# A Mamba and mixture-of-experts block: two more scan states summed by rows on VectorE, small steps moved to ScalarE and GpSimd, a reordered first block with 82 identity matmuls

**Profile.** How to read it: one execution, slowest core, us unless ns; L and a number is a source line. 1 busy time by engine, 2 the same in 40 slices (tenths; PEclk the granted TensorE clock), 3 DMA queues, 4 the chain that set the end, 5 groups by cost and what they waited for, 6 DMA issues and landing times.

```text
span 1365.7 us, 26543 instructions
## 1 busy us (share of the span) xinstructions
PE 1312.0 (96%) x9314; PEld 1233.5 (90%) x9314; DVE 1242.2 (91%) x1644; ACT 1193.1 (87%) x1990; POOL 1243.7 (91%) x625
## 2 busy tenths in 40 slices
PE   2599999999999999999999999999999999999998
PEld 2589999999999999999999999999999999999987
DVE  4598989999899999999999899999989999998987
ACT  3889899889889988999899989989998999988984
POOL 2789999999989999999999999999999999999996
PEclk9899999999999999999999999999999999999999
DMA  6544344534434544444444434434443444434442
GB/s 167 153 133 122 118 130 126 129 115 128 128 113 127 140 121 122 127 119 122 124 125 129 123 114 123 144 115 129 121 124 115 130 131 127 121 119 118 124 133 70
DMA packets 184533, 170.76 MB, mean 125 GB/s; under 512 B 42672, under 2 KB 167632, under 8 KB 184400
## 3 DMA queue, kind: packets, MB, share of 16 engines
q1 hardware_dynamic: 150608, 121.86, 30.7%
q10 hardware_dynamic: 33792, 47.20, 12.1%
HBM read 163.72 MB, written 5.24 MB: 124 GB/s over the span
## 4 chain that ended last, share of the span: by engine, by line
PE 53%; DVE 16%; POOL 12%; ACT 9%; issue 9%; ACTq 1%; SPq 0%; DMA 0%; DVEq 0%; POOLq 0%
PE pair_ps L849 22%; PE out_ps L967 12%; PE front_ps L849 7%; POOL state L468 6%; DVE state L750 5%; PE turn_ps L929 5%; PE out_ps L977 3%; ACT decay L546 3%; DVE acc L757 3%; POOL state L477 3%; POOL moe L483 2%; DVE u L767 2%; ACT L546 2%; DVE dt L738 2%; DVE moe L774 1%
## 5 line engine op out<-in xcount | busy, mean ns | idle before, releaser
L750 DVE TENSOR_TENSOR_SCAN state<-decay,state 128x512 f32<-128x512 f32 x512 | 615.0, 1213 | 70.6 <-ACT decay L546 67.4
L468 POOL TENSOR_TENSOR state<-du,b_rep 128x1024 f32<-128x1024 f32 x256 | 639.2, 2505 | 29.0 <-DVE u L767 28.9
L546 ACT ACTIVATE decay<-dt,neg_a 128x255 f32<-128x255 f32 x1024 | 437.2, 467 | 39.6 <-DVE state L750 27.2
L967 PE MATMUL out_ps<-w_down,moe 128*128 128x256 f32 x1536 | 353.0, 379 | 0.1
L483 POOL TENSOR_TENSOR moe<-moe,rw_rep 128x512 f32<-128x512 f32 x192 | 285.9, 1492 | 45.8 <-DVE moe L774 36.5
L967 PEld LDWEIGHTS out_ps<-w_down,moe 128*128 128x128 f32 x1536 | 283.1, 190 | 34.6 <-issue 0.5
L849 PE MATMUL pair_ps<-xnT_hi,w_up_hi 128*128 128x256 f32 x768 | 228.7, 298 | 8.9 <-ACT moe L554 8.7
L477 POOL TENSOR_TENSOR state<-state,c_rep 128x1024 f32<-128x1024 f32 x96 | 228.6, 2382 | 2.7 <-DVE state L750 2.7
L546 ACT ACT_TABLE_LOAD x176 | 225.8, 1283 | 3.1
L849 PE MATMUL pair_ps<-xnT_hi,w_gate_hi 128*128 128x256 f32 x768 | 223.2, 291 | 0.6 <-DVE moe L774 0.5
L849 PE MATMUL pair_ps<-xnT_hi,w_up_lo 128*128 128x256 f32 x768 | 217.6, 283 | 0.0
(11 more groups left out here) (112 smaller groups left out, 2055.2 us busy)
## 6 DMA issues: line engine op xcount, KB each, us to landing
w_down<-in_L_ffn_w_down_dram SPq DMA_DIRECT2D x384, 128.0 KB, 2.6
b_rep<-b_dram ACTq DMA_DIRECT2D x128, 256.0 KB, 3.4
rw_rep<-rw_dram SPq DMA_DIRECT2D x256, 96.0 KB, 2.6
rw_rep<-rw_dram SPq DMA_DIRECT2D x256, 64.0 KB, 2.7
c_rep<-b_dram ACTq DMA_DIRECT2D x96, 128.0 KB, 3.1
rw_rep<-rw_dram SPq DMA_DIRECT2D x256, 32.0 KB, 2.5
x_in<-L_attn_input_states_dram SPq DMA_DIRECT2D x16, 256.0 KB, 3.5
res<-L_attn_input_states_dram SPq DMA_DIRECT2D x16, 256.0 KB, 4.1
```

Source lines behind the costliest of these rows:

```text
L468: pool.tensor_tensor(state[:, n % STATES, :, :], du2[:, q, :, :], b_rep[:, n // BCH % 2, n % BCH, :][:, None, :].broadcast_to([P, ET, T]), ...
L546: last = act.activation(decay[:, h, j, 1:T], dt[:, q, e, 1:T], ACT.Exp, scale=neg_a[:, e, n:n + 1])
L750: dve.tensor_tensor_scan(x, decay[:, h, :, :].rearrange("p e t -> p (e t)"), x, 0.0, ALU.mult, ALU.add).then_inc(scanned, 1)
L967: last = pe.matmul(out_ps[:, c, :], moe[:, p % RING, j, c * P:(c + 1) * P], w_down[:, p % RING, j, :], start=(p == 0 and j == 0 and c == 0 ...
```

**Timings so far.**

- median of 3 runs: 1366.85 us (1365.02 to 1368.0)
- the profiled execution: 1367.53 us, span 1365.7 us
- PE (TensorE) busy: 1312.0 us, 96%
- DVE (VectorE) busy: 1242.2 us, 91%
- ACT (ScalarE) busy: 1193.1 us, 87%
- POOL (GpSimd) busy: 1243.7 us, 91%
- chain that ended last: PE 53%, DVE 16%, POOL 12%, ACT 9%, issue 9%

**Task.**

```python
def _L0_attn_ref(input_states, W_in, conv_kernel, conv_bias, W_x, W_dt, b_dt, W_out, A_log, D):
    ...
    proj = jnp.einsum('blh,he->bel', input_states, W_in)
    hidden, gate = jnp.split(proj, 2, axis=1)
    x = lax.conv_general_dilated(hidden, conv_kernel, window_strides=(1,), padding=((K - 1, K - 1),), feature_group_count=E)[..., :l]
    hidden = jax.nn.silu(x + conv_bias[None, :, None])
    hs_ble = hidden.transpose(0, 2, 1)
    ssm_p = jnp.einsum('ble,ed->bld', hs_ble, W_x)
    dt, Bm, Cm = jnp.split(ssm_p, [TR, TR + N], axis=-1)
    dts = jax.nn.softplus(jnp.einsum('blr,re->ble', dt, W_dt) + b_dt)
    A = -jnp.exp(A_log.astype(jnp.float32))
    dA = jnp.exp(dts[..., None] * A[None, None])
    dBu = dts[..., None] * Bm[:, :, None, :] * hs_ble[..., None]
    # per token: state = dA * state + dBu; y = sum over the 16 states of state * C
    ...
    y = (scan_out + hidden * D[None, :, None]) * jax.nn.silu(gate)
    return jnp.einsum('bel,eh->blh', y, W_out)

def _L0_ffn_ref(hidden_states, router_w, w_gate, w_up, w_down):
    ...
    probs = jax.nn.softmax(logits.astype(jnp.float32), axis=-1)
    rw, sel = jax.lax.top_k(probs, K)
    rw = rw / jnp.sum(rw, axis=-1, keepdims=True)
    def body(acc, operand):
        e, wg, wu, wd = operand
        w_e = jnp.sum(jnp.where(sel == e, rw, jnp.zeros_like(rw)), axis=-1)
        h = jax.nn.silu(x @ wg) * (x @ wu)
        return (acc + h @ wd * w_e[:, None], None)
    ...

def reference(...):
    xn = _layernorm(x, axis=-1)
    x = x + _L0_attn_ref(xn, ...) + _L0_ffn_ref(xn, ...)
```

**Change tried.** States 5 and 9 leave the transposed group: VectorE scans them into the PSUM bank of their decays (`scan`), multiplies each half there with the row of C (`row_product`) and adds it to u (`add_half`), and the exponentials of the next state wait for that addition. The normalisation becomes scale and shift on ScalarE, with the shift worked out on GpSimd; the selection of the router is a subtraction on GpSimd and a scaled copy on ScalarE (`share`). In the first block the front uses three banks, W_in comes in one half first, and the router is its own chain. All slot lists now have three forms: first block, middle blocks, last block. Before certain slots of the first block TensorE issues 4 to 50 matmuls of the identity with itself into `out_ps`, 82 in all, whose result is not used.

```diff
-    BY_ROW = [n for n in range(NS) if n in ((2, 4, 6, 8, 10, 12))]
...
+    BY_ROW = [n for n in range(NS) if n in ((2, 4, 5, 6, 8, 9, 10, 12))]
...
-    FRONT = ["xnT", "hid0", "hid1", "logits", "weightsT", "low", "lowT", "dt0", "dt1"]
...
-    BY_SCALAR = [name for name in FRONT if name not in ("xnT", "logits")]
...
+    FRONT = ["xnT", "hid0", "hid1", "low", "lowT", "dt0", "dt1"]
+    ROUTER = ["logits", "weightsT"]
+    BY_SCALAR = FRONT[1:]
...
-    UNIT_AT = [0, 1, 5, 19, 21, 24, 37, 39, 45, 53, 55, 57, 59, 65, 65, 83, 83, 84, 106, 109, 109, 115, 122, 122]
...
+    UNIT_AT = [[-48, -22, -8, 3, 22, 27, 27, 36, 37, 47, 51, 63, 63, 66, 72, 81, 81, 87, 96, 102, 108, 113, 113, 115],
+               [-3, -2, 4, 23, 26, 30, 30, 35, 36, 42, 45, 49, 49, 52, 55, 81, 85, 95, 101, 104, 108, 108, 114, 115],
+               [-7, 0, 14, 37, 38, 46, 51, 57, 65, 65, 66, 69, 71, 71, 77, 89, 105, 110, 134, 139, 139, 165, 185, 186]]
...
+    C_LOAD_AT = [[-11, 7, 26, 43, 44, 62, 69, 86], [-10, -10, 26, 40, 41, 61, 70, 80], [-22, -22, 31, 43, 57, 63, 82, 92]]
+    ROWS_BY_VECTOR = [n for n in BY_ROW if n in ((5, 9))]
+    ROW_SUMS = sorted(BY_ROW, key=lambda n: n if n in ROWS_BY_VECTOR else n + ROW_LAG)
+    PAIRS_BY_VECTOR = [p for p in range(PAIRS) if p in (())]
+
+
+    WARM_AT = [[-119, 4], [-59, 15], [1, 50], [14, 7], [24, 6]]
...
-        splits = [(w_in[0][:, k, :], w_in[1][:, k, :], w_in_d[k * P:(k + 1) * P, :]) for k in range(HT)]
+        w_in_rows = w_in_d.rearrange("(k p) e -> p k e", p=P)
+        splits = [(w_in[0][:, :, 0:E], w_in[1][:, :, 0:E], w_in_rows[:, :, 0:E])]
...
+        GATE_SPLIT = 1 + (WGROUPS - 1) * 2 * HT
+        splits.insert(GATE_SPLIT, (w_in[0][:, :, E:2 * E], w_in[1][:, :, E:2 * E], w_in_rows[:, :, E:2 * E]))
...
+        def front_bank(i, name):
+
+            if i == 0 and name in ("hid1", "lowT", "dt1"):
+                return turn_ps[:, 0, :].rearrange("p (j t) -> p j t", j=2)
+            if i == 0 and name in ROUTER:
+                return turn_ps[:, 1, :].rearrange("p (j t) -> p j t", j=2)
+            return front_ps
+
+        def weights_rows(i):
+
+            return acc[0:X, 1, 0:T] if i == 0 else rwT
+
...
+        def row_half(i, n, h):
+
+            return (i * len(ROWS_BY_VECTOR) + ROWS_BY_VECTOR.index(n)) * 2 + h + 1
+
+        def wait_summed(eng, i, k, h=1):
+
+            if k < 0:
+                eng.wait_ge(skip_ready, i + 1)
+            elif ROW_SUMS[k] in ROWS_BY_VECTOR:
+                eng.wait_ge(row_summed, row_half(i, ROW_SUMS[k], h))
+            else:
+                eng.wait_ge(row_added, row_at(i, ROW_SUMS[k]))
+
+        def row_multiplied(eng, i, n, h=1):
+
+            if n in ROWS_BY_VECTOR:
+                eng.wait_ge(row_ready[1], row_half(i, n, h))
+            else:
+                of = [k for k in BY_ROW if k not in ROWS_BY_VECTOR]
+                eng.wait_ge(row_ready[0], i * len(of) + of.index(n) + 1)
 
...
+                pool.tensor_tensor(minus_mean[:, :], moments[:, :, 0], minus_one[:, :], ALU.mult).then_inc(mean_ready, 1)
                 pool.wait_ge(var_ready, i + 1)
                 pool.tensor_tensor(rstd[:, :], var_eps[:, :], minus_half[:, :], ALU.pow).then_inc(rstd_ready, 1)
+                pool.wait_ge(mean_ready, i + 1)
+                pool.wait_ge(rstd_ready, i + 1)
+                pool.tensor_tensor(shift[:, :], minus_mean[:, :], rstd[:, :], ALU.mult).then_inc(shift_ready, 1)
+
+            def select(i):
+                pool.wait_ge(rw_step, 2 * i + 1)
+                pool.tensor_tensor(rest[:, :, :], expl[:, :, :], rest[:, :, :], ALU.subtract).then_inc(selected, 1)
...
-                    if before in BY_ROW:
+                    if before in ROWS_BY_VECTOR:
+                        pool.wait_ge(scanned, half_at(at, before, 1))
+                    elif before in BY_ROW:
...
                     act.wait_ge(dt_ready, i + 1)
-                if not (isinstance(i, int) and i == 0 and n == 0):
-                    act.wait_ge(scanned, half_at(i, n - 1, h))
+                before, of = (n - 1) % NS, i if n > 0 else i - 1
+                if before in ROWS_BY_VECTOR and of >= 0:
+                    act.wait_ge(row_summed, row_half(of, before, h))
+                    act.activation(decay[:, h, 1, 0:1], dt[:, q, 2 * h, 0:1], ACT.Copy, scale=0.0)
+                elif of >= 0:
+                    act.wait_ge(scanned, half_at(of, before, h))
                 for j in range(2):
                     e = 2 * h + j
...
+            def share(i):
+
+                act.wait_ge(rw_step, 2 * i + 2)
+                act.wait_ge(selected, i + 1)
+                if i > 0:
+                    act.wait_ge(weights_filled, i)
+                for c in range(TT):
+                    last = act.activation(rw[:, c, :], rest[:, c, :], ACT.Copy, scale=inv[:, c:c + 1])
+                last.then_inc(rw_ready, 1)
+
+            def normed(i):
+                act.wait_ge(shift_ready, i + 1)
+                for c in range(TT):
+                    last = act.activation(x_in[:, c, :], x_in[:, c, :], ACT.Identity, bias=shift[:, c:c + 1], scale=rstd[:, c:c + 1])
+                last.then_inc(xn_ready, 1)
+
+            def store_weights(i, q):
+                act.wait_ge(weights_filled, i + 1)
+                act.activation(weights_rows(i), front_bank(i, "weightsT")[0:X, 0, :], ACT.Copy).then_inc(weights_read, 1)
+                act.wait_ge(weights_read, i + 1)
+                act.dma_start(rw_dram[q, :, :], weights_rows(i)).then_inc(rw_stored, 16)
...
-            def normed(i):
-                dve.wait_ge(rstd_ready, i + 1)
-                for c in range(TT):
-                    last = dve.tensor_scalar(x_in[:, c, :], x_in[:, c, :], moments[:, c, 0:1], rstd[:, c:c + 1],
-                                             ALU.subtract, ALU.mult)
-                last.then_inc(xn_ready, 1)
-
...
+                    dve.match_replace(rest[:, c, :], top[:, c, :], expl[:, c, :], 0.0)
                 dve.tensor_reduce(topsum[:, :], top[:, :, :], AX_X, ALU.add).then_inc(rw_step, 1)
-                dve.wait_ge(rw_step, 3 * i + 1)
+                dve.wait_ge(rw_step, 2 * i + 1)
                 dve.reciprocal(inv[:, :], topsum[:, :]).then_inc(rw_step, 1)
-                dve.scalar_tensor_tensor(out=rest[:, :, :], in0=rest[:, :, :], scalar=0.0, in1=expl[:, :, :],
-                                         op0=ALU.is_lt, op1=ALU.mult).then_inc(rw_step, 1)
-                dve.wait_ge(rw_step, 3 * i + 3)
-                if not (isinstance(i, int) and i == 0):
-                    dve.wait_ge(front_filled, filled(i - 1, "weightsT"))
-                dve.scalar_tensor_tensor(out=rw[:, :, :], in0=rest[:, :, :], scalar=1.0,
-                                         in1=inv[:, :, None].broadcast_to([P, TT, X]), op0=ALU.mult, op1=ALU.mult).then_inc(rw_ready, 1)
 
...
                 x = state[:, n % STATES, 2 * h:2 * h + 2, :].rearrange("p e t -> p (e t)")
-                dve.tensor_tensor_scan(x, decay[:, h, :, :].rearrange("p e t -> p (e t)"), x, 0.0,
-                                       ALU.mult, ALU.add).then_inc(scanned, 1)
+                a = decay[:, h, :, :].rearrange("p e t -> p (e t)")
+                dve.tensor_tensor_scan(a if n in ROWS_BY_VECTOR else x, a, x, 0.0, ALU.mult, ALU.add).then_inc(scanned, 1)
...
+            def row_product(i, n, h):
+
+                r = i * NR + BY_ROW.index(n)
+                dve.wait_ge(scanned, half_at(i, n, h))
+                dve.wait_ge(c_loaded[r % ROWS], (r // ROWS + 1) * 16)
+                x = decay[:, h, :, :]
+                dve.tensor_tensor(x, x, c_rep[:, r % ROWS, :][:, None, :].broadcast_to([P, 2, T]), ALU.mult).then_inc(row_ready[1], 1)
+
+            def add_half(i, q, n, h):
+
+                wait_summed(dve, i, ROW_SUMS.index(n) - 1, h)
+                row_multiplied(dve, i, n, h)
+                x = u2[:, q, 2 * h:2 * h + 2, :]
+                dve.tensor_tensor(x, x, decay[:, h, :, :], ALU.add).then_inc(row_summed, 1)
+
...
                     if name == "hid0":
                         pe.wait_ge(front_read_v, i + 1)
-                        if first_pair(i):
-                            wait_split(pe, HT)
-                    else:
+                        if i == 0:
+                            pe.wait_ge(split[0], 1)
+                    elif i > 0:
                         pe.wait_ge(taps_done, 2 * i + 1)
                     for j in range(2):
...
+            def router_logits(i, q):
+
+                if i > 0:
+                    pe.wait_ge(taps_done, 2 * i + 2)
+                else:
+                    pe.wait_ge(front_read_v, 1)
+                ps = front_bank(i, "logits")
+                for c in range(TT):
+                    last = split_product(ps[:, 0, c * X:(c + 1) * X], lambda a, k: xnT[a][:, q, k, c * P:(c + 1) * P],
+                                         lambda b, k: router[b][:, k, :])
+                last.then_inc(logits_filled, 1)
...
```

(87 more changed lines are left out.)

217 lines of the change are left out of this document (141 added, 76 removed).

**Outcome.** Faster: a run takes 1.8% less time than it did.

The kernel after takes 1342.02 us (median of 4 runs, 1341.5 to 1342.44) against 1367.36 us for the kernel before beside it: ratio 0.9818, 95% interval 0.9806 to 0.9830, or 25.3 us less. The forecast of 1334 us (1317 to 1349) named the side and held the time, but it expected 33 us, and from other places.

What follows compares the result with a forecast made beforehand. The prediction took TensorE to bound the middle of the kernel. It summed 25 us (transposes) + 5.7 (first-block banks) + 2.3 (identity matmuls) = 33 us of gain, for 1334 us, in a range of 1317 to 1349 us.

Steps and rivals of the forecast that it cites:

- TensorE bounds the middle, so the transposes leave the time: Middle blocks: 16 transposes leaving TensorE, 1.74 us per block, 27.8 us in 16 blocks, of which 25 us were counted.
- VectorE comes out even: VectorE, per block: loses 4.8 us of additions and normalisation, gains 5.4 us of products and additions; about even.
- The rival, that the held bank of the decays delays exponentials and scans: Bank of states 5 and 9 held 1.34 us longer per 64 halves; 86 us if exposed, about 1420 us; slower: chance 0.04.
- 5.7 for the banks: First block: second W_in product (2.95 us) and router's logits (2.76 us) leave the chain with banks of their own, 5.7 us.
- 2.3 for the identity matmuls: First block, 40 to 60 us: if identity matmuls hold up the granted clock of 0.77, 0.23 comes back, 2.3 us.

**Why the prediction was right on the side and wrong on the sum.**

**The main cause.** The kernel became 25.3 us faster, 1.8%, mostly from two things. In the profiles the first block ended 11.2 us earlier, because its front is a shorter chain: the step input of the scan, GpSimd's first product of the scan part, starts at 37.27 us in place of 49.19. The fourteen middle blocks became 0.95 us shorter at their period, 81.43 to 80.48 us, 11.0 us in all, because work and order were changed together: 16 transposes left TensorE, and the lists of slots set every engine's steps anew. Issuing the 16 transposes again gives back 0.57 of the 0.95 us; the rest was not taken apart. The last block gave 2.7 us.

**"TensorE bounds the middle, so the transposes leave the time" was the step that failed.** It was read from TensorE being busy 199.08 of 200 us at full clock, and gave 25 us for 1.74 us of transposes per block. With 1.3 us of transposes per block taken out of the kernel before and nothing else changed, 21 us of TensorE's work, the time fell from 1367.2 to 1365.4 us and the period from 81.43 to 81.33 us. The chain of waits turned from 53% TensorE to 14%, and TensorE was still busy 197.46 of 200 us. VectorE and GpSimd were 4 to 5 us per block behind by their busy time, and the forecast took that distance for room. It isn't room: each engine works through a fixed order, and a chain that passes from engine to engine (exponentials, scan, sum of the state, refill of its buffer) was nearly as long as the block of TensorE. That such chains existed is shown by the turn to VectorE (38%) and ScalarE (24%); which of their steps held the time was not tested. The Trainium skill warns of the reading, in "Perfetto Trace Analysis", section Identifying the Most-Contended Engine: matmul busy time is no good measure of how near TensorE is to its limit, and the busy time of its weight loads should be looked at. This trace agrees: 96% of matmul time but 90% of weight loads before, beside 91% on VectorE and on GpSimd, and from 200 to 400 us 187.69 us of weight loads beside 187.81 and 188.71.

**What the transposes were worth after the change.** With 16 transposes per block issued again in the kernel after, the time rose from 1342.02 to 1350.93 us and the period from 80.48 to 81.05 us. So in the new order their absence is worth 0.57 us per block, a third of their 1.74 us, where in the old order 1.3 us of transposes were worth 0.10. The other 0.38 us of the 0.95 come from the rest: order, the normalisation on ScalarE, and a GpSimd whose busy time fell by 9.8 us in all although it got new steps, since its weighing products took 1309 ns where they took 1492. These were not separated. Nor is the new order bound by one engine: 1.3 us per block taken from TensorE, VectorE or GpSimd in it gave 1344.4, 1346.7 and 1336.8 us, with periods of 80.52, 80.48 and 80.11 us against 80.48.

**"VectorE comes out even" was right.** The two states' products and additions were put at 0.67 us and took 0.692 and 0.678 us each; VectorE was busy 1242.2 us before and 1239.6 after.

**The rival, that the held bank of the decays delays exponentials and scans, did not come true.** Had it been exposed, 86 us were to be lost. Between 200 and 1200 us VectorE waited for exponentials 52.5 us before and 23.7 us after. ScalarE did wait, 10.5 us, for the additions that free the bank, and had the time. But the near relation of this rival is real: with only the normalisation moved to ScalarE in the order of before, and 1.3 us of transposes per block left out, the kernel took 1381.4 us, 1.05% more than before, with 68.1 us of such waits and 10.3 us of a new one, for ScalarE's copy of the transposed input. The moves of this change pay in its own order, not in the old one.

**The first block was forecast at 8 us, 5.7 for the banks and 2.3 for the identity matmuls, and gave 11.2.** The second W_in product (2.95 us) and the router's logits (2.76 us) left the chain as said. What the forecast missed stood around them: the logits' subtraction, exponential and a table load of ScalarE behind them (together 2.1 us, from the end of the logits to the silu), the second scaled copy (1.03 us), and a W_in whose first half is split in one piece, so that the first product starts 1.6 us earlier and not behind GpSimd's split. Together the silu that ends the convolution starts 10.5 us earlier. With one bank again in the first block the kernel took 1364.6 us; that includes a shifted order, 5.2 us of identity matmuls in the chain and a granted clock of 0.59 in place of 1.00 from 20 to 40 us, so it bounds the banks' share and does not size it.

**The identity matmuls were put at 2.3 us, from the wrong stretch.** Without them the kernel took 1348.0 us (ratio to before 0.9863, interval 0.9841 to 0.9885, against 0.9818), 6.0 us more; two of its executions took 1345.0 and 1346.0 us and two 1350.1 and 1350.2, and the profile of the first shows 2.7 us at the end of the first block. The term was read from the clock of 0.77 between 40 and 60 us. The clock there was 0.74 without them and 1.00 with them, but there the chain stood almost wholly on GpSimd. What they shortened stood earlier: the logits and the second W_in product start their matmuls 0.12 us apart in place of 0.21, which brings the silu 2.2 us forward, and the eight matmuls of the first low-rank product take 2.42 us in place of 3.83. The levels are 1.2 and 2.4 GHz, and the two spacings are nearly those of the two levels; a window at 0.74 has spent part of its time at the lower one, while TensorE worked only 6.33 of 20 us. The Trainium skill, "TensorE: Matmul & The Clock Gate", section What's actually happening, says that the throttled clock is the default and that activity releases it; this trace agrees, with 0.12 us between matmuls where four identity matmuls ran ahead of the first product, and 0.21 us where none did. That the size came near for the better two executions, from a stretch where nothing was gained, is luck.

**Why the sum still came near.** The account of the middle, 25 us, was all transposes; what came in the middle and last block was 13.7 us, and part of that was the new order, which was not counted. The first block's extra 3 us made up for a little. The range held the time with a partly wrong account behind it, so that the time fell inside it is in part luck.

**What to carry to other kernels.**

When several engines are each over 90% busy in fixed orders, the one at 99% is not yet the limit: take the disputed work out alone, and if the time stays, the price of that work in the sum is near zero as long as the order stays. A large share of one engine in the chain that ended last can flip to another for a tenth of a per cent; read it as one of several equal chains. Start and end stages have their own chain, and here the steps that left it were worth their full length, small copies and a table load included: 10.5 us.

**What the runs showed of the hardware that was not expected.**

The same kernel starts at different granted clocks from one execution to the next, and in the runs here executions at the lower mean clock took mostly 4 to 6 us more. With the transposes put back three executions at a mean clock of 0.999 to 1.000 took 1350.6 to 1351.2 us and one at 0.995 took 1356.62; with GpSimd relieved it was 1336.6 to 1336.9 us at 0.999 to 1.000 and 1342.13 at 0.995. The profiles put the difference at the start. With the transposes put back the clock was 0.85 from 80 to 100 us, and block 0 ended at 153.0 us; with VectorE relieved it was 1.00, and block 0 ended at 148.1 us. First the former, then the latter:

```profile
80.00:100.00 20.00, 20.00 (x130) 18.93 (x130) 15.55 (x26) 15.27 (x27) 15.72 (x8) 0.85 0.35 110
...
80.00:100.00 20.00, 18.92 (x142) 18.03 (x141) 17.56 (x29) 17.14 (x31) 19.64 (x10) 1.00 0.46 134
```

Already from 20 to 40 us, where the two programs are the same, the clock was 0.91 in the former and 1.00 in the latter. A difference of 5 us at block 0 is thus no safe sign of an edit in the middle blocks; periods are compared instead.

GpSimd's products changed their durations with nothing changed in them: weighing a pair took 1492 ns before and 1309 after, the step input 2364 and 3285 ns, at the same shapes. The traces show what stood beside them. Of the kernel after, two GpSimd products of the same kind, and the VectorE instruction beside the second:

```profile
577.88 2.37 POOL L580 TENSOR_TENSOR state<-state,c_rep 128x1024 f32<-128x1024 f32 x1
...
593.73 3.30 POOL L580 TENSOR_TENSOR state<-state,c_rep 128x1024 f32<-128x1024 f32 x1 [0.35 <-DVE state L878]
...
593.56 1.20 DVE L891 TENSOR_TENSOR u<-u,state 128x1024 f32<-128x1024 f32 x1
```

L891 (L767 before) is VectorE's addition of a state to u, with both inputs in SBUF. Of the 192 weighing products before, 66 overlap it by over half a microsecond and take 1.88 us in the mean, the other 126 take 1.29; after, only 7 overlap it so. The step input overlaps it in 15 of 16 blocks after and takes 3.35 us there, and 2.36 us in the one block where it does not, as in all 16 before. Not every product is slowed: 32 state inputs after overlap it and take 2.44 us in the mean, where the others take 2.39. This agrees with the Trainium skill, "GPSIMD Engine Reference", section Specifications, which has GpSimd share its SBUF interfaces with VectorE and contend with instructions of two SBUF inputs.
